# Expert tiles between the last attention products: a reordering of three engine queues in a fused attention and mixture-of-experts kernel

## The edit

On all engines the tail of block 7 and the first tiles are woven in another order:
- `xg`: the four buffers of `xg_more` are now 0 to 3, those over `work` 4 to 7. SP waits for the last phi only ahead of tile 4, and loads tile 16 behind the fourth pad store in place of behind the eighth.
- TensorE: `rows_t(0)` goes into the last attention step, behind its wait for the mask and ahead of the transposes of the output before the last. `layer1(0)` goes ahead of the last output's transposes and `layer1(1)` behind them; each tile's steps up to tile 5 move forward against the tail.
- ScalarE and VectorE follow in the same manner. `place` of block 6 goes from behind `normalise` to behind `ot_low` of the last step. The four GELUs and their four splits (`g_parts`) stand together. `place` and the second plan of block 7 go behind biases: rows and weights of tiles 10 and 11 first, then the plan, each of its later steps one tile later.
- GpSimd: the chunks of block 6 are scattered one for each store of the tiles 0 to 2.
- The ending: TensorE puts x3 into the four half units first, ahead of all their results; the shift is now a multiply on GpSimd behind the power (`unit_scale`), with the mean negated by VectorE (`u_nm`); unit 0 is scaled ahead of the last two stores.

```diff
-        xg = xg + [xg_more[:, n * 2 * ROW:(n + 1) * 2 * ROW] for n in range(RING // 2)]
+        xg = [xg_more[:, n * 2 * ROW:(n + 1) * 2 * ROW] for n in range(RING // 2)] + xg
...
-            sp.wait_ge(k_phi, PAIRS * B)
             for t in range(EARLY - 1):
+                if t == RING // 2:
+                    sp.wait_ge(k_phi, PAIRS * B)
                 load_tile(t)
...
-            load_tile(EARLY - 1)
+                if e == E // 2 - 1:
+                    load_tile(EARLY - 1)
...
+                if not nxt:
+                    pe.wait_ge(lg_sb, B - 1)
+                    rows_t(0)
                 if g > 0:
                     otr(g - 1)
...
+            def unit_x3(u):
+                pe.matmul(unit_bank(u), ident[:, :], unit_rows(u), start=True, stop=False)
+
             def unit_sum(u):
                 pe.wait_ge(ld_z[u], 16)
                 out = unit_bank(u)
-                pe.matmul(out, ident[:, :], unit_pairs(u, 0), start=True, stop=False)
-                pe.matmul(out, ident[:, :], unit_pairs(u, 1), start=False, stop=False)
-                pe.matmul(out, ident[:, :], unit_rows(u), start=False, stop=True).then_inc(c_mm, 1)
+                pe.matmul(out, ident[:, :], unit_pairs(u, 0), start=False, stop=False)
+                pe.matmul(out, ident[:, :], unit_pairs(u, 1), start=False, stop=True).then_inc(c_mm, 1)
...
-            rows_t(0)
-            otr(g_last)
-            rows_t(1)
             pe.wait_ge(ld_w2_b1, 32)
             pe.wait_ge(w1lo, E)
+            rows_t(1)
             layer1(0)
+            otr(g_last)
+            layer1(1)
             wo_acc(g_last)
             rows_t(2)
-            layer1(1)
+            layer2(0)
             pe.wait_ge(cnt_sb, B)
             y_t(b, R)
-            layer2(0)
+            layer1(2)
             rows_t(3)
-            layer1(2)
             layer2(1)
+            layer1(3)
+            rows_t(4)
             h2_t(b, S)
-            rows_t(4)
-            layer1(3)
             layer2(2)
+            layer1(4)
+            rows_t(5)
             ffn1_three()
-            rows_t(5)
-            layer1(4)
+            layer2(3)
             ffn1_last()
-            layer2(3)
+            layer1(5)
+            rows_t(6)
             pe.wait_ge(gelu_sb, b * NF + 2)
             ffn2(b, R)
-            rows_t(6)
-            layer1(5)
             layer2(4)
...
+            rows_hi(0)
             act.wait_ge(w1lo, E)
             w1_stage(0)
             w1_stage(1)
-            rows_hi(0)
-            ot_high(B * PAIRS - 1)
             rows_hi(1)
             act.wait_ge(ld_w2_b1, 32)
             hidden_relu(0)
+            ot_high(B * PAIRS - 1)
             w1_stage(2)
+            hidden_relu(1)
             y_copy(b)
...
             gate_exp(b)
-            weigh(7)
             rows_hi(10)
             w1_stage(10)
+            weigh(7)
             hidden_relu(9)
+            rows_hi(11)
+            w1_stage(11)
             weigh(8)
+            hidden_relu(10)
+            weigh(9)
...
             states(g_last)
-            normalise(g_last)
-            place(B - 2, bkB)
             dve.wait_ge(w1lo, E)
             w1_stage(0)
             rows_lo(0)
-            ot_low(g_last)
+            normalise(g_last)
             w1_stage(1)
             rows_lo(1)
             dve.wait_ge(ld_w2_b1, 32)
             hidden_relu(0)
+            ot_low(g_last)
+            place(B - 2, bkB)
             w1_stage(2)
...
             top2(b)
+            rows_lo(10)
             bias2(7)
-            rows_lo(10)
+            place(b, R)
             w1_stage(10)
             hidden_relu(9)
-            place(b, R)
+            rows_lo(11)
+            bias2(8)
             plan_classes()
+            w1_stage(11)
+            hidden_relu(10)
             fill_padding()
             plan_padding()
-            bias2(8)
-            late = {9: plan_counts, 10: lambda: experts_of(le2, REST, ntc2[:, :], step2[:, :]),
-                    11: lambda: rows_of(le2, EARLY, REST), 34: lambda: unit_first(0), 35: lambda: unit_second(0, 1),
+            bias2(9)
+            late = {10: plan_counts, 11: lambda: experts_of(le2, REST, ntc2[:, :], step2[:, :]),
+                    12: lambda: rows_of(le2, EARLY, REST), 34: lambda: unit_first(0), 35: lambda: unit_second(0, 1),
...
+            def unit_scale(u):
...
                 pool.tensor_tensor(u_rs[:, u, 0:n], u_ve[:, u, 0:n], neg_half[:, 0:n], ALU.pow).then_inc(c_r, 1)
-
-            scatter_two(b - 1, 0)
+                pool.wait_ge(c_r, nth)
+                pool.tensor_tensor(u_nmr[:, u, 0:n], u_nm[:, u, 0:n], u_rs[:, u, 0:n], ALU.mult).then_inc(c_nm, 1)
+
+            scatter_chunk(b - 1, 0)
             twice(b)
             rstds(1, b)
-            store(0)
-            scatter_chunk(b - 1, 2)
-            store(1)
-            scatter_chunk(b - 1, 3)
-            for t in range(2, 5):
+            for t in range(CH - 1):
+                store(t)
+                scatter_chunk(b - 1, t + 1)
+            for t in range(CH - 1, 5):
                 store(t)
...
-            for t in range(9, TILES):
+            for t in range(9, TILES - 2):
                 store(t)
-            for u in TURN:
-                unit_rstd(u)
+            unit_scale(0)
+            store(TILES - 2)
+            store(TILES - 1)
+            for u in TURN[1:]:
+                unit_scale(u)
```

More of the change, by code:

```diff
@@ L176, in build @@
         u_stats, u_mv = per_chunk(6), per_chunk(2)
-        u_ve, u_rs, u_nmr = (per_chunk(1)[:, :, :, 0] for _ in range(3))
+        u_ve, u_rs, u_nmr, u_nm = (per_chunk(1)[:, :, :, 0] for _ in range(4))
         assert spot[0] <= WORK * T
@@ L612, in b_free, with expert, rows_t @@
                 pe.wait_ge(k_phi, min(g + 2, B * PAIRS))
+            X, L, Y, R, S = bank[0], bank[2:4], bank[5:7], bank[1], bank[7]
+            def expert(t):
+                return pe.value_load(tile_e[0:1, t:t + 1], min_val=0, max_val=E - 1)
+            def rows_t(t):
+                n = t % RING
+                if t >= 1:
+                    pe.wait_ge(xt_lo, t)
+                pe.wait_ge(ld_xg[n], 16 * (t // RING + 1))
+                for k in range(2):
+                    mm = pe.transpose(X[:, blk(k)], xg[n][:, k, 0:D], ident[:, :])
+                mm.then_inc(xt_mm, 1)
             def step(b, p):
@@ L728, in _ @@
                     step(b, p)
[L732 to L744, removed]
             def layer1(t):
@@ L857, in _ @@
             pe.wait_ge(ld_x3, 16 * B)
-            for u in BY_PE[:-2]:
-                unit_sum(u)
+            for u in BY_PE:
+                if UNITS[u][2] == CH:
+                    unit_x3(u)
+                    unit_sum(u)
             pe.wait_ge(yb_sb, TILES)
-            for u in BY_PE[-2:]:
+            for u in BY_PE[-4:]:
+                unit_x3(u)
+            for u in BY_PE[-4:]:
                 unit_sum(u)
@@ L1098, in _ @@
             hidden_relu(0)
+            ot_high(B * PAIRS - 1)
             w1_stage(2)
+            hidden_relu(1)
             y_copy(b)
             rows_hi(2)
-            hidden_relu(1)
             w1_stage(3)
-            rows_hi(3)
             weigh(0)
             hidden_relu(2)
-            scale2(b, S)
-            rows_hi(4)
-            h2_copy(b)
+            rows_hi(3)
+            w1_stage(4)
             weigh(1)
             hidden_relu(3)
-            w1_stage(4)
-            gelus(b, (0, 1), (bkF, R))
+            rows_hi(4)
+            scale2(b, S)
+            h2_copy(b)
+            w1_stage(5)
             weigh(2)
-            gelus(b, (2,), (bkF, R, S))
+            hidden_relu(4)
             rows_hi(5)
-            hidden_relu(4)
+            gelus(b, (0, 1, 2), (bkF, R, S))
             gelus(b, (NF - 1,), (bkF,) * NF)
+            w1_stage(6)
+            hidden_relu(5)
+            rows_hi(6)
             weigh(3)
-            w1_stage(5)
-            w1_stage(6)
-            rows_hi(6)
             y2_copy(b, R)
-            hidden_relu(5)
             weigh(4)
@@ L1139, in _ @@
             gate_exp(b)
-            weigh(7)
             rows_hi(10)
             w1_stage(10)
+            weigh(7)
             hidden_relu(9)
+            rows_hi(11)
+            w1_stage(11)
             weigh(8)
+            hidden_relu(10)
+            weigh(9)
             late = {EARLY + 2 + i: lambda i=i: load_x3(i) for i in range(B)}
-            for t in range(9, TILES):
+            for t in range(10, TILES):
                 if t + 2 == EARLY:
@@ L1642, in _ @@
             hidden_relu(0)
+            ot_low(g_last)
+            place(B - 2, bkB)
             w1_stage(2)
+            hidden_relu(1)
             rows_lo(2)
-            residual1_tail()
-            hidden_relu(1)
+            w1_stage(3)
             dve.wait_ge(ld_b2, 16)
             bias2(0)
-            w1_stage(3)
+            residual1_tail()
+            hidden_relu(2)
             rows_lo(3)
             norm2(b)
```

(16 more changed lines are left out.)

28 lines of the change are left out of this document (2 added, 26 removed).

## The computation

```python
# per sequence: linear attention with 16 heads of 64, then an FFN, then an outer residual and norm
x1 = x + linear_attention(layernorm(x), Wq, Wk, Wv, Wo)      # cumulative K V^T, divided by q . cumsum(k)
x2 = x1 + gelu(layernorm(x1) @ Wf1) @ Wf2
x3 = layernorm(x + x2)
# over all 4096 tokens: each goes to the best 2 of 8 experts
gate = softmax(x3 @ gate_w + gate_b); topv, topi = top_k(gate, 2); topv /= topv.sum()
y = sum over the two experts e of topv_e * (relu(x3 @ w1[e] + b1[e]) @ w2[e] + b2[e])
out = layernorm(x3 + y)
```

## Where the time went without the edit

| | us |
|---|---|
| Median of three runs | 681.49 |
| Range of the runs | 680.20 to 681.53 |
| The profiled execution's own time | 683.78 |
| Its span | 681.8 |
| TensorE busy | 653.0 |
| VectorE busy | 529.3 |
| ScalarE busy | 441.2 |
| GpSimd busy | 248.4 |

### One profiled run, no edit

How to read it: one execution, slowest core, us unless ns; L and a number is a source line. 1 busy time by engine, 2 the same in 40 slices (tenths; PEclk the granted TensorE clock), 3 DMA queues, 4 the chain that set the end, 5 groups by cost and what they waited for, 6 DMA issues and landing times.

```text
span 681.8 us, 23205 instructions
## 1 busy us (share of the span) xinstructions
PE 653.0 (96%) x9322; PEld 558.5 (82%) x9322; DVE 529.3 (78%) x1565; ACT 441.2 (65%) x879; POOL 248.4 (36%) x273
## 2 busy tenths in 40 slices
PE   5899999999999999999999999999989989999995
PEld 4678878888888888788878888887769989999983
DVE  5877788887898788888878887888877777666675
ACT  5665785578568666946784786568447555666646
POOL 6400014035114312431341233034216557666664
PEclk9999999999999999999999999999989999999998
DMA  8430010011101000100110010001131233254536
GB/s 245 129 72 3 2 33 18 18 34 33 33 14 54 17 18 19 49 26 15 30 47 17 20 33 2 18 20 32 30 92 41 68 110 118 82 155 129 170 133 185
DMA packets 46953, 40.27 MB, mean 59 GB/s; under 512 B 9152, under 2 KB 41536, under 8 KB 46848
## 3 DMA queue, kind: packets, MB, share of 16 engines
q1 hardware_dynamic: 37264, 25.78, 13.4%
q0 software_dynamic: 4784, 10.39, 4.5%
q10 hardware_dynamic: 4800, 2.62, 1.4%
HBM read 23.12 MB, written 15.66 MB: 57 GB/s over the span
## 4 chain that ended last, share of the span: by engine, by line
PE 67%; DVE 17%; ACT 11%; issue 2%; DMA 0%; POOL 0%; DVEq 0%; ACTq 0%; POOLq 0%
PE banks_o L764 9%; PE banks_sc L592 5%; PE banks_o L572 5%; PE banks_o L584 4%; DVE work L1308 4%; PE bank_u L605 3%; PE bank_q L457 3%; PE bank_q L459 3%; PE bank_u L565 3%; PE bank_q L458 3%; ACT work L947 2%; DVE work L1324 2%; PE bank_k L457 2%; PE banks_sc L457 2%; PE banks_sc L469 2%
## 5 line engine op out<-in xcount | busy, mean ns | idle before, releaser
L1776 POOL DMA_INDIRECT routed_rows<-routed,slot x64 | 63.1, 986 | 140.1 <-DVE slot L1304 89.7
L870 ACT ACTIVATE work<-bank_u 128x384 f32<-128x384 f32 x64 | 31.4, 491 | 76.0 <-PE bank_u L605 75.8
L1324 DVE TENSOR_TENSOR work<-banks_sc,causal 128x1024 f32<-128x1024 f32 x64 | 77.7, 1214 | 0.0
L764 PE MATMUL banks_o<-w,work 128*128 x624 | 77.6, 279 | 0.0
L764 PEld LDWEIGHTS banks_o<-w,work 128*128 128x128 f32 x624 | 74.3, 195 | 0.3 <-issue 0.2
L572 PE MATMUL banks_o<-v_aug,work 128*64 128x65 f32 x2048 | 70.7, 221 | 0.0
L572 PEld LDWEIGHTS banks_o<-v_aug,work 128*64 128x64 f32 x2048 | 65.3, 138 | 0.0
L1308 DVE SCALAR_TENSOR_TENSOR work<-bank_k,work 128x512 f32<-128x512 f32 x64 | 44.1, 689 | 21.2 <-ACT work L947 21.2
L1308 DVE SCALAR_TENSOR_TENSOR work<-bank_q,work 128x512 f32<-128x512 f32 x64 | 43.7, 683 | 19.9 <-ACT work L941 19.6
L592 PE MATMUL banks_sc<-work 64*64 64x128 f32 (+1 forms) x2048 | 55.8, 247 | 0.2
L1766 POOL TENSOR_TENSOR gT_lo<-work,gT_hi 128x512 fp32r<-128x512 f32 x28 | 37.2, 1348 | 50.4 <-DVE gT_hi L1238 50.4
(11 more groups left out here) (338 smaller groups left out, 1828.7 us busy)
## 6 DMA issues: line engine op xcount, KB each, us to landing
work<-in_L_attn_x SPq DMA_DIRECT2D x16, 256.0 KB, 2.9
work<-routed_rows SPq DMA_DIRECT2D x20, 132.0 KB, 2.1
xg_more<-routed_rows SPq DMA_DIRECT2D x19, 132.0 KB, 2.1
stage<-in_L_ffn_w SPq DMA_DIRECT2D x8, 256.0 KB, 2.6
moe_input<-routed SPq DMA_DIRECT2D x8, 256.0 KB, 2.7
work<-moe_input ACTq DMA_DIRECT2D x8, 256.0 KB
v_aug<-expert_results SPq DMA_DIRECT2D x4, 512.0 KB, 6.2
out<-work SPq DMA_DIRECT2D x6, 256.0 KB, 2.8
```

What stands on the lines that cost most here:

```text
L764: mm = pe.matmul(Y[t % 2][:, blk(k)], hTe[t % 2][:, f, blk(k)], w2[:, bass.ds(e[t] * F + f * D, D)], start=(f == 0), stop=(f == NF - 1))
L1324: dve.tensor_tensor(am_all.rearrange("p (x m) s -> p x (m s)", m=2), sc_banks.rearrange("p (x s) -> p x s", s=2 * P), causal[:, :, :].rear ...
L1776: pool.indirect_dma_start(rows_d, bass.IndirectOffsetOnAxis(slot[:, k, c:c + 1], 0), routed[:, c, k, :], None).then_inc(sct, 16)
```

## Measured

New time over old: 0.9936, so faster.

| us | before | after |
|---|---|---|
| Median, 6 runs each | 681.13 | 676.89 |
| Range of the runs | 680.20 to 682.51 | 676.05 to 678.41 |
| The profiled execution's own time | 683.78 | 676.36 |
| Its span | 681.8 | 674.6 |

The ratio is 0.9936, 95% interval 0.9921 to 0.9952. By the medians the kernel is 4.2 us faster, where 8 were forecast (673.5 against 681.49). The time lies inside the range of 671.0 to 678.0. Profile against profile the difference is 7.4 us. That the two figures differ is half of this case.

The account below looks back on a forecast made before the run. TensorE, busy 96% of the span, bounds the kernel; only idle gaps, low clock and the ending can yield time. 4.5 + 4.9 - 0.2 - 0 = 9.2 us gives 674.6 or 672.3; forecast 673.5 us, range 671.0 to 678.0.

Parts of the forecast that it names:

- The seam: Between attention and expert tiles: 1.74 us idle and 3.0 of low clock go, 4.8 together, 4.5 taken; bounds 1.0 to 4.8.
- The base: Starting time: profiled 683.78 gives 674.6, the median 681.49, 2.3 lower, gives 672.3; a value between was forecast, 673.5.
- Two terms of my sum: Low-clock time recovered: 3.0 us at the seam, and half of 3.50 us around the last plan.
- the clock falls again: Rival: one or both stretches, seam or plan, stay at the low clock, costing 1.7 to 4.7; say 676.5 us; chance 0.17.
- The plan: Around the last plan, tiles 8 to 17: 5.9 us lost, 1.0 of waits left, gain 4.9; bounds 2.0 and 5.9.
- My walk: New order followed through around the plan: 1.0 us of waits left, 0.4 at tile 12, the rest at tiles 13 to 16.
- some tenths: Waits at tiles 13 to 16, where 1.5 to 2.2 us of planning stand between bias and low half.
- The loads: Tile 17's load margin falls from 4.7 to 0.4 us, tile 18's is 0.7; 0.2 us taken off for both.
- The rival: Tile 17 or 18's load late: 1.5 us idle, perhaps 1.7 of low clock; say 677 us; chance 0.13.
- The ending: Tail after the expert tiles: shift multiplied on GpSimd, ScalarE's rate ends the kernel as much; 0 taken, -0.7 to +1.0.
- The bound of +1.0: Upper end of the range given for the tail's effect, -0.7 to +1.0 us around 0.

Follow-up runs that it names:

- the old kernel traced again: The kernel before, unchanged, run again beside 23 runs of itself: 681.17 us, ratio 0.999; its traced span was 680.0 in place of 681.8.
- the 56: All executions of the unchanged old kernel in the three sets; three at clock 0.989 took 682.6 to 683.4 us, 17 at 0.996 and above 679.9 to 682.0.
- the evened plan: Against the changed kernel with GpSimd finished early: tile 12's rows and weights sooner, padding and last plan steps later; 675.18 us, 0.9909 of the old kernel.
- its partner: Changed kernel with the last two half units' 1/deviation and shift moved off GpSimd, rerun in the third set: 674.74 us, 0.9902 of the old kernel.
- the second: Profile of the changed kernel run once more, nothing altered, in the second set: 677.19 us, 0.9927 of the old kernel; span 676.2.
- the last experiment: Changed kernel with the shift on VectorE and all powers behind the last store again, x3 still first: 676.80 us, 0.9932 of the old kernel.
- the version with GpSimd early: Changed kernel with the last two half units' root on ScalarE, reciprocal and multiply on VectorE instead of GpSimd: 675.06 us, 0.99 of the old kernel.
- the seam alone: Old kernel with all of the change but the plan's and the ending's part: 679.02 us, 0.9953 of the old kernel.
- the plan again: Old kernel with only the plan's part of the change, run a second time: 678.55 us over seven runs, 0.9963 of the old kernel.

## Afterwards

### Why the prediction was right or wrong

**The seam was right in size, wrong in its parts.** 4.5 forecast, 4.43 found (4.50 from the same product on). That the parts' errors cancel is luck. The fall of the clock cost 2.4 us, not 3.0, because a faster TensorE waits longer for the same releases; the order brought 2.1, not 1.5: the idle time went from 2.20 to 0.43 us. All nine traces of the new order kept the clock at 1.00 there.

**The base was wrong.** This step failed: "the profile does not say which stalls those runs have less of", and from it the middle between 674.6 and 672.3. It did say so, in the rows I had used. The stretches at the lower clock are what the profiled execution had more of: the old kernel traced again lacks the one around the plan and is 1.8 us shorter by just that. Two terms of my sum, 3.0 and some 1.75 us of clock, were gains over that execution and not over a run as they mostly are. All of the 2.3 us should have been taken from the gain: 674.6, not 673.5. The other traces fit. The clock fell in two of five traces with the old seam and in three of four with the old plan order. As an estimate, 0.4 times 2.4 and 0.75 times 1.8 are 2.3 us, lost by a usual execution of the old kernel, where the profiled one lost 4.2 and so would be 679.6 without any; the fastest of the 56 took 679.88. The rival "the clock falls again" looked for the same lottery in the wrong kernel.

**The plan was too large by 1.2.** 4.9 forecast, 3.65 found, of it 1.76 clock and 1.9 order. My walk left 1.0 us of waits up to tile 16; the trace leaves 1.76 there (22.26 us against 20.5) and 0.57 more between tiles 16 and 17 (3.96 us, before 3.39), a step that my walk left out. The intervals from tile 12 to 17 are 3.58, 3.99, 3.42, 3.89 and 3.96 us, 1.9 over five steady ones of 3.39. That the planning between a bias and a low half costs more than "some tenths" is borne out by the evened plan, in which tiles 12 to 16 took 0.8 us less than in its partner (14.17 against 15.01).

**The loads.** 0.2 was taken off, with margins of 0.4 and 0.7 us. In the first profile the margin was 0.7 and the cost nothing; in the second TensorE waited 1.02 us. The rival had the right place, TensorE's wait for tile 17; the fall of the clock that it thought possible did not follow, and its row appears in some executions only. What I had named as tight was the plan's last entry and GpSimd's queue. The wait that ends last is for a pad store, and the last four pads stand behind tile 16's load, which is held until the store of tile 8 has landed. Whether putting that load back behind all pads would remove the wait was not tried, so this part of the cause is argued from the rows and not shown.

**The ending was wrong in mechanism.** 0 was taken, because ScalarE "ends with two half units back to back", "so its own rate ends the kernel as much as the shift does". ScalarE's last apply does end as long behind the first unit product as before (19.25 and 19.23 us). But it is GpSimd's drain that ends the program, and there GpSimd's last operation, 0.8 us later, shows in full; by the last experiment about 0.5 of it comes from x3 first and 0.3 from the multiplies. The bound of +1.0 held it. The ten multiplies took 0.196 to 0.201 us each, with 2 elements for each partition as with 4, and the same multiply of 128x2 took VectorE 0.16 (in the version with GpSimd early): 1.2 times. The Trainium skill's GPSIMD Engine Reference (Performance versus the Vector engine) has 1.96 times, measured on 2048 elements; this trace does not bear that out for so few.

**The sum again.** From 673.5 to 676.89: 1.1 for the base, 0.1 for the seam, 1.25 for the plan (the largest), 0.8 for the ending, less 0.2 set aside for loads and 0.2 that lies around the span (1.8 in place of 2.0), and 0.5 by which the median of the new kernel lies above its profiled execution, in which no load was late: 3.35 of 3.4.

### What to carry to other kernels

Before terms are taken from one profiled execution, subtract from its time whatever comes and goes between executions, above all stretches at the lower clock: a reordering that cures them gains only in the executions that have them. Look at what ends the program, down to the engines' drains, before work is put on GpSimd in the last microseconds; here the end followed it microsecond for microsecond, and giving its last four small operations to other engines was worth 2.1 us. And when a queue holds a load that is needed soon, ask of each store in front of it what it waits for.

### What had not been expected of the hardware

- GpSimd's drain ends 4.95 to 5.05 us behind its last operation in all fourteen traces, whatever the others do. ScalarE's ends within 0.1 us of its last operation.
- With the same wait of 0.88 us at the seam, TensorE's clock fell in two traces of the old order and stayed up in three, where a wait of 0.95 us followed. The fall cost 2.4 us. Waits of 1.02 and 1.50 us for tile 17's load left the clock up. The length of one wait does not tell.
- The steady interval between tiles is 3.39 us in most executions and 3.42 in some (the seam alone, the plan again, the shift on VectorE), from the first steady tile to the last: 22 tiles, 0.7 us, at a granted clock of 1.00 in both. No run here says why.
- By the end of SP's wait the last pad store, issued at 565.0 us, had landed at 570.2 in one execution of the new kernel, and at 568.1, issued at 564.3, in another: 5.2 and 3.8 us for 132 KB, where loads of that size took 2.1.
